# Scores and maxima of two heads on two row halves of TensorE

### What is the reference?

```python
# layer 0
attn1 = softmax(einsum('bhqd,bhkd->bhqk', q1, k1) * SCALE)
attn2 = softmax(einsum('bhqd,bhkd->bhqk', q2, k2) * SCALE)
x = einsum('bhqk,bhkd->bhqd', attn1 - lambda_full * attn2, v1)
# then RMS norm, projection, residual, LayerNorm, top-2 of 8 experts

# layer 1
attn = softmax(einsum('bhqd,bhkd->bhqk', Q, K) / sqrt(D_K))
out = einsum('bhqk,bhkd->bhqd', attn, V)
# then projection, residual, LayerNorm, top-2 of 8 experts
```

### What does the change do?

The heads are halved. The first 8 heads lie in stack rows 0 to 63 and the other 8 in rows 64 to 127; term t of channel d stands in row 8d + t of its half (stride 8), ones against two parts of the maximum in the last two rows of each half. A unit takes 10 loads instead of 20, into three stack slots of a whole unit instead of four of half a unit. In a step the four scores alternate between the halves, into two PSUM banks, and the two maxima matmuls are of one head of each half for one query tile. The sum of products of parts stays the same except that the maximum has two parts, not three. The program is written out step by step with its offsets (`A_...`) on one axis, and the constant set-up, the order of output columns and the prefetch offsets follow.

```diff
 TERMS = [(0, 0), (1, 1), (0, 1), (1, 0), (0, 2), (2, 0)]
-TROWS = len(TERMS) * HD
-MROW = 96
+HALF = P // 2
+ROW_STEP = 8
+MAX_PARTS = 2
+MROW = HALF - MAX_PARTS
+SLOTS_U = 3
...
-        stack = sb("stack", [P, 4, HH, KQ], BF16)
+        stack = sb("stack", [P, SLOTS_U, HH, KQ], BF16)
...
-                        for i in range(4):
-                            ins = nc.tensor.matmul(score[s % 2][:, i, :],
-                                                   stack[:, slot, 4 * pp + i, kt * P:(kt + 1) * P],
-                                                   stack[:, slot, 4 * pp + i, NK:KQ], start=True, stop=True)
-                        ins.then_inc(z["qk_done"], 1)
...
-                        for t in range(QT):
-                            if some(gm, 1):
-                                pe.wait_ge(z["mx_taken"], at(lambda j: 2 * gm(j) + t - 1))
-                            nc.tensor.matmul(maxs[t], stack[0:MROW, slot, s % 8, NK + t * P:NK + (t + 1) * P],
-                                             stack[0:MROW, slot, s % 8, 0:NK], start=True, stop=True
-                                             ).then_inc(z["mx_ready"], 1)
...
+            def scores(g):
...
+                if g >= 2:
+                    pe.wait_ge(z["exp_done"], g - 1)
+                for i in range(2):
+                    for f in range(2):
+                        rows = stack[HALF * f:HALF * f + HALF, slot, s // KT * 2 + i]
+                        nc.tensor.matmul(score[g % 2][:, 2 * f + i, :], rows[:, kt * P:(kt + 1) * P], rows[:, NK:KQ],
+                                         start=True, stop=True).then_inc(z["qk_done"], 1)
+
+            def maximum(m, f):
...
+                slot, t = u % SLOTS_U, s % QT
+                if s == 0:
+                    pe.wait_ge(z["stack_in"][slot], 16 * STACK_DMAS * (u // SLOTS_U + 1))
+                if m:
+                    pe.wait_ge(z["mx_taken"], 2 * m + f - 1)
+                rows = stack[HALF * f:HALF * f + MROW, slot, s // QT]
+                nc.tensor.matmul(maxs[f], rows[:, NK + t * P:NK + (t + 1) * P], rows[:, 0:NK],
+                                 start=True, stop=True).then_inc(z["mx_ready"], 1)
...
+                if layer.step(g, 0) is not None:
+                    scores(g)
+                for f in range(2):
+                    if m is not None:
+                        maximum(m, f)
+                for name, u in layer.jobs(g):
+                    job(name, u)
+                if p is not None:
+                    outputs(p)
...
+                    act.wait_ge(z["qk_done"], 4 * (g + 1))
...
+                nc.vector.tensor_reduce(row_max[:, c % 2, t, 4 * f + h:4 * f + h + 1], maxs[f], axis=AX.X,
+                                        op=ALU.max, negate=True).then_inc(z["mx_taken"], 1)
```

More of the change, by code:

```diff
@@ L65 @@
 class Layer:
-    loops = 2
-    tail = 2
     def __init__(self, n):
@@ L73, in __init__ @@
         self.units = 2 * B if self.diff else B
-        self.pairs = self.units // 2
         self.steps = self.units * UNIT
+        self.span = range(A_LOAD, self.steps + R_SCATTER - UNIT + 1)
         self.order = {}
-        for g in range(-PAIR, self.steps + 2 * PAIR):
+        for g in self.span:
             for job in self.jobs(g):
[L79 to L84, removed]
@@ L86, in ends @@
-    def ends(self, u):
-        return not self.diff or u % 2 == 1
-    def jobs(self, g):
[L91 to L109, removed]
+                self.order[job] = len(self.order)
@@ new lines, in unit, with lead, end, chunk @@
+    def unit(self, g, p):
+        u, w = divmod(g - p, UNIT)
+        return u if w == 0 and 0 <= u < self.units else None
+    def lead(self, g, p):
+        u = self.unit(g, p)
+        return u if u is not None and (not self.diff or u % 2 == 0) else None
+    def end(self, g, p):
+        u = self.unit(g, p)
+        return u if u is not None and (not self.diff or u % 2 == 1) else None
+    def chunk(self, g, p):
+        c, w = divmod(g - p, UNIT // 2)
+        return c if w == 0 and 0 <= c < 2 * self.units else None
@@ new lines, in step @@
+    def step(self, g, p):
+        return g - p if 0 <= g - p < self.steps else None
+    def jobs(self, g):
+        found = [("ct", self.lead(g, A_CT)), ("k", self.unit(g, A_K)), ("xt", self.lead(g, A_XT)),
+                 ("q", self.unit(g, A_Q)), ("v", self.lead(g, A_V)), ("mt", self.chunk(g, A_MT)),
+                 ("ot", self.unit(g, P_OT)), ("on", self.end(g, P_ON)), ("proj", self.end(g, P_PROJ)),
+                 ("rt", self.end(g, R_XT)), ("rs", self.end(g, R_SCORE)), ("rc", self.end(g, R_COUNT))]
+        return [(name, u) for name, u in found if u is not None]
@@ L138, in live @@
     def live(self, f, n):
-        return self.it is not None or 0 <= f(self.j) < n
+        return 0 <= f(self.j) < n
     def some(self, f, least):
[L143 to L154, removed]
@@ new lines, in att_sync, with load_context, load_ones @@
+            cs = a["ctx_1024"].rearrange("b (t p) c -> b p t c", p=P)
+            def load_context(u):
+                b = layer.batch(u)
+                if b:
+                    sp.wait_ge(z["job_ready"], layer.order[("ct", u - (2 if layer.diff else 1))] + 1)
+                sp.dma_start(ctx_sb[:], cs[b]).then_inc(z["ctx_in"], 16)
+            def load_ones():
+                sp.wait_ge(zero_done, SLOTS_U + 1)
+                for f in range(2):
+                    rows = stack[HALF * f + MROW:HALF * f + HALF].rearrange("p c h k -> p (c h) k")
+                    sp.dma_start(rows[:, :, 0:NK], ones_row[0:MAX_PARTS].rearrange("p (o k) -> p o k", o=1).broadcast_to(
+                        [MAX_PARTS, SLOTS_U * HH, NK])).then_inc(ones_done, 16)
@@ new lines, in spread @@
+            def spread(u, keys):
+                slot = u % SLOTS_U
+                if n == 0 and u == 0 and keys:
+                    load_ones()
+                sp.wait_ge(z["split_step"], 6 * u + (3 if keys else 6))
+                if keys and u >= SLOTS_U:
+                    sp.wait_ge(z["qk_done"], 4 * UNIT * (u - SLOTS_U + 1))
+                for t, (qp, kp) in enumerate(TERMS):
+                    src = parts[:, u % 2]
+                    dst = stack[t:P:ROW_STEP, slot]
+                    landed = z["stack_in"][slot]
+                    if keys and qp != kp:
+                        sp.dma_start(dst[:, :, 0:NK], src[:, kp, 0:NK]).then_inc(landed, 16)
+                    if not keys and qp == kp:
+                        sp.dma_start(dst[:, :, :], src[:, kp, :]).then_inc(landed, 16)
+                    if not keys and qp != kp:
+                        sp.dma_start(dst[:, :, NK:KQ], src[:, qp, NK:KQ]).then_inc(landed, 16)
@@ new lines, in send_maxima @@
+            def send_maxima(c):
+                slot, h = c // 2 % SLOTS_U, 4 * (c % 2)
+                sp.wait_ge(z["job_taken"], layer.order[("mt", c)] + 1)
+                for f in range(2):
+                    sp.dma_start(stack[HALF * f + MROW:HALF * f + HALF, slot, h:h + 4, NK:KQ],
+                                 max_rows[HH * f:HH * f + HH, c % 2, :]).then_inc(z["mrow_in"][c % 2], 16)
+            for g in layer.span:
+                u = layer.lead(g, A_LOAD)
+                if u is not None and u > 0:
+                    load_context(u)
+                c = layer.chunk(g, A_MT)
+                if c is not None:
+                    send_maxima(c)
+                u = layer.unit(g, A_KEYS)
+                if u is not None:
+                    spread(u, True)
+                u = layer.unit(g, A_QUERIES)
+                if u is not None:
+                    spread(u, False)
+                if n == 0 and g == layer.steps + UNIT:
@@ L624, in emit, with job @@
                     load_biases(sp)
-            run_blocks(sp, layer, emit)
         def att_tensor(pe, layer):
             n, z = layer.n, S[layer.n]
-            def job(blk, s, name, u, no):
-                at = blk.at
-                if name != "first":
-                    if blk.some(no, 1):
-                        pe.wait_ge(z["job_taken"], at(no))
+            def job(name, u):
+                no = layer.order[(name, u)]
+                if no:
+                    pe.wait_ge(z["job_taken"], no)
@@ new lines, in outputs @@
+            def outputs(p):
+                u, s = divmod(p, UNIT)
+                col, pp, kt = s // 8, s // 4 % 2, s % KT
+                if s == 0 and u:
+                    pe.wait_ge(z["o_taken"], u)
+                if s % 8 == 0 and (not layer.diff or u % 2 == 0):
+                    pe.wait_ge(z["vpad_ready"], 4 * layer.batch(u) + 2 * col + 2)
+                pe.wait_ge(z["exp_done"], p + 1)
+                for i in range(4):
+                    ins = nc.tensor.matmul(oacc[32 * i:32 * i + 32, col, :], vpad[:, col, pp, kt, i, :],
+                                           probs[:, p % 4, i, :], start=(s == 0), stop=(s % 8 == 7),
+                                           skip_group_check=True)
```

(270 more changed lines are left out.)

708 lines of the change are left out of this document (192 added, 516 removed).

### Where does the old version spend its time?

One profiled execution on the slowest core, in us unless ns is written; L12 is line 12 of the kernel. 1 busy time (PEld: TensorE's weight loads), 2 busy tenths in 40 slices (PEclk: granted clock), 3 DMA queues, 4 the chain that ended last, 5 costly groups with the idle time before them and its releaser, 6 DMA issues.

```text
span 1180.8 us, 23332 instructions
## 1 busy us (share of the span) xinstructions
PE 1022.6 (87%) x7545; PEld 538.5 (46%) x7545; DVE 786.7 (67%) x2056; ACT 615.9 (52%) x897; POOL 433.8 (37%) x769
## 2 busy tenths in 40 slices
PE   3799999999999999983999945999999996399993
PEld 1244444444444444461666622444445443166662
DVE  4877788888888888625444437778787874444445
ACT  1167766767676767771333321576666573133331
POOL 5253545353534343331222222334354533222221
PEclk9599999999999999995999975799999997599997
DMA  3365452424242423101111133233445400011114
GB/s 88 61 167 131 97 141 45 90 49 91 48 94 46 92 49 81 49 17 54 39 42 37 40 91 59 55 54 78 96 88 112 92 15 19 27 37 42 41 39 119
DMA packets 82710, 80.12 MB, mean 68 GB/s; under 512 B 10553, under 2 KB 74561, under 8 KB 82593
## 3 DMA queue, kind: packets, MB, share of 16 engines
q1 hardware_dynamic: 71184, 45.48, 20.0%
q0 software_dynamic: 11408, 33.15, 9.7%
HBM read 28.09 MB, written 21.60 MB: 42 GB/s over the span
## 4 chain that ended last, share of the span: by engine, by line
PE 71%; DVE 12%; issue 5%; DMA 3%; ACT 3%; POOL 3%; SPq 2%; POOLq 1%; DVEq 0%; ACTq 0%
PE ps L717 15%; PE ps L748 15%; PE ps L731 13%; PE ps L1384 12%; DVE row_max L936 5%; PE ps L1406 4%; PE ps L1395 3%; PE ps L641 2%; ACT s_act L1349 2%; DMA stack<-max_rows 1%; POOLq L1562 1%; DVE xn L1001 1%; PE ps L650 1%; PE ps L647 1%; DVE x_all L565 1%
## 5 line engine op out<-in xcount | busy, mean ns | idle before, releaser
L936 DVE TENSOR_REDUCE row_max<-ps 128x1 f32<-128x512 f32 x768 | 501.4, 685 | 125.7 <-PE ps L731 121.9
L773 ACT ACTIVATE probs<-ps 128x1024 f32<-128x1024 f32 x384 | 393.4, 1024 | 185.9 <-PE ps L717 183.9
L731 PE MATMUL ps<-stack 96*128 96x512 bf16 x768 | 257.5, 404 | 42.0 <-DVE row_max L936 25.6
L748 PE MATMUL ps<-probs,vpad 128*32 128x256 f32 x3072 | 249.0, 392 | 0.4 <-ACT outT L766 0.3
L717 PE MATMUL ps<-stack 128*128 128x256 bf16 x1536 | 238.4, 278 | 4.3 <-DMA stack<-max_rows 4.3
L717 PEld LDWEIGHTS ps<-stack 128*128 128x128 bf16 x1536 | 120.5, 98 | 173.9 <-issue 126.8
L1384 PE MATMUL ps<-w_exp,s_rowsT 128*128 x312 | 155.8, 623 | 6.7 <-ACT s_act L1349 3.7
L1320 POOL DMA_INDIRECT results<-s_out,s_place x78 | 74.5, 955 | 221.5 <-DVE s_dest L1542 169.6
L731 PEld LDWEIGHTS ps<-stack 96*128 96x128 bf16 x768 | 76.0, 99 | 128.1 <-DVE row_max L936 100.4
L1343 ACT COPY s_hidT<-ps 128x512 f32<-128x512 f32 x78 | 45.7, 586 | 162.2 <-PE ps L1395 162.2
L1530 DVE COPY s_out<-ps 128x128 f32<-128x128 f32 x78 | 22.8, 292 | 138.2 <-PE ps L1406 138.2
(11 more groups left out here) (199 smaller groups left out, 1013.4 us busy)
## 6 DMA issues: line engine op xcount, KB each, us to landing
stack<-parts SPq DMA_DIRECT2D x192, 64.0 KB
rows_in<-zero_rows POOLq DMA_DIRECT2D x21, 520.0 KB, 5.8
w_exp<-in_L_ffn_w_dram POOLq DMA_DIRECT2D x40, 256.0 KB
stack<-parts SPq DMA_DIRECT2D x96, 96.0 KB
stack<-parts SPq DMA_DIRECT2D x192, 32.0 KB
s_rows<-rows_in SPq DMA_DIRECT2D x78, 65.0 KB, 1.8
ctx_sb<-in_ctx_dram SPq DMA_DIRECT2D x16, 256.0 KB, 3.1
w_exp<-results SPq DMA_DIRECT2D x32, 128.0 KB, 2.7
```

The lines of the kernel that those rows point to most:

```text
L731: nc.tensor.matmul(maxs[t], stack[0:MROW, slot, s % 8, NK + t * P:NK + (t + 1) * P], stack[0:MROW, slot, s % 8, 0:NK], start=True, stop=Tr ...
L748: ins = nc.tensor.matmul(oacc[32 * i:32 * i + 32, f, :], vpad[:, f, pp, kt, i, :], probs[:, sp_ % 4, i, :], start=(sp_ % UNIT == 0), stop= ...
L773: nc.scalar.activation(probs[:, s % 4], score[s % 2], ACT.Exp, scale=SCALE).then_inc(z["exp_done"], 1)
L936: nc.vector.tensor_reduce(row_max[:, c2, t, s % 8:s % 8 + 1], maxs[t], axis=AX.X, op=ALU.max, negate=True).then_inc(z["mx_taken"], 1)
```

### What were the times without the change?

| What | us |
|---|---|
| median time | 1180.39 |
| profiled execution: time, span | 1182.85, 1180.8 |
| PE busy | 1022.6 (87%) |
| DVE busy | 786.7 (67%) |
| ACT busy | 615.9 (52%) |
| POOL busy | 433.8 (37%) |
| chain that ended last | PE 71%, DVE 12% |

### What happened to the run time?

New time over old: 0.9582, so faster.

The kernel went from 1180.57 to 1131.18 us (medians of 4 runs each); the ratio is 0.9582 with a 95% interval of 0.9561 to 0.9603. The profiled execution has a span of 1131.4 us against 1180.8 us.

The account below looks back on a forecast made before the run. VectorE was to become the limit of the attention steps, at 1.46 us at best. At 1.60 us a step, 0.19 us less over 384 steps, 73 us come off 1180, giving about 1108 us, between 1065 and 1155 us.

Parts of the forecast that it names:

- The direction and its cause: Attention stages: TensorE sets the pace, and pairs on two row halves make the kernel faster, chance 0.88.
- VectorE enters the limit: Attention steps: with TensorE's work cut, VectorE becomes the limit, at 1.46 us a step at best.
- TensorE's saving: Attention stretch, 100 to 500 us: half the scores' and maxima's time goes, 135 of 390 us, leaving about 1.14 us a step.
- The waiting allowance: Attention steps: VectorE still waits somewhat at the two maxima buffers, so a step takes 1.60 us, above its 1.46 us floor.
- The slower clock: Attention steps: TensorE waiting for VectorE gets the lower clock, 2.28 us for a third of steps, about 1195 us; slower: 0.08.

### Why was the prediction right, and where its sizes were off?

**The direction and its cause were right.** The prediction said that TensorE sets the pace of the attention stages and that pairs on two row halves would take time off it. The main cause of the measured 49.4 us is the scores running two at a time: four take 0.39 us of TensorE instead of 0.61 us. With the scores of a step all read from one half, the kernel took 1172.73 us instead of 1131.18, and with scores and maxima read from one half 1201.65 us. The Trainium skill, "TensorE: Matmul & The Clock Gate", Part 3 on packing small matmuls, says that small matmuls at different tile positions of the array run concurrently. The trace agrees: two maxima matmuls take 0.38 us together and 0.59 us when both are read from one half.

**VectorE enters the limit: right, but not as the only limit.** The prediction had VectorE take over as the limit. With the reductions cut from 682 to 418 ns the changed kernel fell from 1131.18 to 1052.66 us (78.5 us), the kernel before only by 27.8 us to 1152.99 us. So the row halves gain 49.4 us with full reductions and 100.3 us with short ones. VectorE alone does not set the step, though: it is idle for 0.31 of its 1.69 us, TensorE is busy 93% of the steady stretch, and putting the scores alone back on one half cost 41.6 us. The two engines hold each other up at the two maxima banks. The Trainium skill, "TensorEngine Tiling (Array Packing)", PSUM Bottleneck, says that tiling speeds up TensorE but not the reading of PSUM. The trace agrees: a reduction of a maxima bank takes 682 ns after the change and 685 ns before.

**The term that was mis-sized is TensorE's saving.** The prediction took half of the scores' and half of the maxima's busy time off TensorE, 0.60 us a step, and so put its work at 1.14 us. Busy time measured 1.57 us a step (352.18 / 225) against 1.74. Three things were wrong. First, the busy times of the groups overlap: scores, maxima and outputs alone add up to 416.3 us in a stretch where TensorE is busy 390.37 us, so half of a group's row cannot be taken off the total. A pair that runs together saves 0.22 us a step and not 0.30, for the scores (0.61 to 0.39 us) as for the maxima (0.60 to 0.38). Second, the maxima started together in only about a third of the steps (70 of 213): they fell by only 0.05 us, from 0.60 to 0.55 us a step, because VectorE frees the two banks one reduction apart (0.60 us in the timeline), and the second matmul then waits instead of running beside the first. With the maxima alone put back on one half the kernel lost only 10.0 us. Third, the side jobs got longer, as told below.

**The waiting allowance was too small.** VectorE's busy time came to 1.38 us a step (310.05 / 225), below the 1.46 us taken as its floor, but the step is 1.69 us and not 1.60: 0.31 us of VectorE's idle time, where the prediction allowed 0.14. The prediction had 73 us from the steps; they gave 22.8 us in the first layer and 19.4 us in the second, and 7 us came from start-up and the times between stages, hence 1131 and not 1108 us. The 1.60 us was a judgment between VectorE's 1.46 and the old 1.79 us and not worked out from TensorE's 1.14 us, so that the error in that term hardly moved the forecast is in part luck.

**A cost nobody priced.** With scores and maxima read from one half the kernel is 21 us slower than before, although scores, maxima and outputs take the same time on TensorE again. The trace shows where the time goes: to the side jobs, full-row matmuls among half-row ones. A job behind the maxima starts about 0.31 us after the second of them, against 0.22 us before. Of two key projections in a row the second starts 0.53 instead of 0.43 us after the first, and a key projection lasts 645 against 592 ns, a query projection 431 against 379 ns. The same holds in the changed kernel, so it pays this too. Added up from start to start over the score steps of both layers, jobs and the way into them take about 25 us more of TensorE than before, which is about the size of the cost. No run put the jobs alone back, so that they are the whole of it is not shown.

**The slower clock did not come.** The strongest way to a slower kernel was TensorE falling to 1.2 GHz while it waits for VectorE. From 100 to 480 us the granted clock is 1.00 and matmuls last as long as before (382 and 275 ns), with TensorE busy 93% of the stretch. Over the second layer's score steps it is 0.96 against 0.97 before, so the clock explains no part of the gain there either.

### What carries over to other kernels?

When two matmuls of half the rows are to run side by side, look at who frees their output banks: if one engine empties the banks one after another, the pair is pulled apart and its gain is not had, as with the maxima here (0.05 us a step, where a pair that runs together saves 0.22 us), whereas the scores, whose two banks are freed by one instruction, kept their pairing. Do not halve the busy time of a group to price such a pair: read from the timeline when the next group starts, since the end of one group already lies under the next (0.61 us of busy time for four scores, but 0.45 us to the next start). Before pricing a faster engine by its own busy time, price the loop that it shares with the next one; cutting the other engine's work in both kernels (27.8 against 78.5 us here) shows how far the limit has moved.

### What did the hardware show that was not expected?

- Partners on two halves need not be of one kind: with a 512-column maxima matmul of the second half issued just ahead of four scores, it started together with the first score, and two maxima and four scores took 0.61 us, as in the changed kernel, and 1.04 us when all lay in one half. A group's own time misleads here: the four scores show 0.60 instead of 0.39 us while TensorE's work per step stays at 1.57 us.
- Full-row fp32 matmuls among half-row ones ran longer, the key projection by 53 ns each (592 to 645 ns) and the query projection by 52 ns (379 to 431 ns), also when all half-row matmuls lay in one half. A job right behind a half-row maxima matmul started 0.31 us after it, against 0.22 us behind one of 96 rows.
